# Cross-attention and a quantised feed-forward layer: weight items split while they are turned, other orders in prologue and last batch, all row sums by pairs

### What is the reference?

```python
def fp4(x):                                  # blocks of 16 along the last axis
    scale = maximum(max(abs(block)) / 6, 1e-12)
    return nearest(block / scale, [0, .5, 1, 1.5, 2, 3, 4, 6]) * sign(block) * scale

# x [8, 224, 512], ctx [8, 750, 512], 16 heads of 32, feed-forward width 1408, all float32
q, k, v = layernorm(x) @ wq.T + bq, ctx @ wk.T + bk, ctx @ wv.T + bv
x = x + softmax(q k^T / sqrt(32)) v @ wo.T + bo
y = layernorm(x)
gate, up = fp4(y) @ fp4(w_gate).T, fp4(y) @ fp4(w_up).T
out = x + fp4(silu(gate) * up) @ fp4(w_down).T
```

### What was edited?

1. Each turned item is split at once: ScalarE writes the high part, VectorE the low part (straight from PSUM), and both are stored, so that an item is 512 KB in memory and no longer 256 KB. The loads bring both parts; the splitting of weights in the last batch and in the feed-forward is gone, and PE waits for the loads alone.
2. In the last batch the low parts of 16 items are loaded after unit 1 and no longer after unit 0; the high parts of 12 items follow at the start of unit 2. In `feed_forward` SyncE issues the loads of all other parts at once, ahead of the load of the last batch's sums (`last_recips`), which stood behind 6 items before.
3. The low part of the output weight moves from GpSimd (unit 0) to VectorE (unit 1). The pieces T and K of units 1 and 2 get fixed slots. Loading and splitting of the attention's third row tile moves from the first feed-forward step to the attention's end.
4. The sums of unit 0 go by pairs too: two GpSimd additions of 448 columns in place of one of 672, and two chunks for PE in place of three.
5. Prologue: the square root's table is loaded ahead of the first norm; the order of the loads of x, of the stores of q (part of them on ScalarE's queue), of the context's low parts and of part of the key stacking is another; PE's wait for the ones stands later.

```diff
-        SUM_CHUNKS = (HALF, 2, 2, 2)
+        SUM_CHUNKS = 2
...
-LAST_SLOTS = {2: (1, 2, 3, 4), 3: (5, 6, 7, 8, 11)}
+LAST_SLOTS = {1: (1, 3, 8, 11), 2: (1, 2, 3, 4), 3: (5, 6, 7, 8, 11)}
+ITEM_SLOTS = {g: (1, 2, 5, 6, 8, 9, 11, 12, 14, 15) for g in (1, 2)}
...
+    def load_items(self, sp, w_s, k, part, dst):
+        first, end = W_GROUPS[k]
+        sp.dma_start(dst.bitcast(F32), w_s[first:end, :, part].rearrange("n p c q -> p n c q")
+                     ).then_inc(self.w_loaded[k], 16)
...
             # attend, SyncE: load_late(g)
                 if g == 0:
                     sp.wait_ge(recips_stored, 16)
                     load_recips(sp, recip_s, s.att_r, 0, s.r_in)
+                elif g == 1:
+                    sp.dma_start(s.xb[:, :], x[0:P, :]).then_inc(s.x_in, 16)
+                    sp.dma_start(s.bo[:, :], bo[None, :].to_broadcast((P, D))).then_inc(s.bo_loaded, 16)
                     sp.wait_ge(v_ready, NCH * B)
                     for k in range(EARLY_GROUPS):
-                        sp.dma_start(s.early_items(first, end).bitcast(F32),
-                                     w_s[first:end].rearrange("n p c q -> p n c q")
-                                     ).then_inc(s.w_loaded[k], 16)
+                        s.load_items(sp, w_s, k, 1, s.early_items(*W_GROUPS[k]))
...
                     if last and g == 0:
                         load_early()
+                    elif last and g == 2:
+                        sp.wait_ge(scores_done, v[g]["scores"])
+                        for k in range(EARLY_GROUPS - 1):
+                            s.load_items(sp, w_s, k, 0, s.kept_hi[:, W_GROUPS[k][0]:W_GROUPS[k][1]])
...
             # attend, GpSimd, unit 0
-                    half_sums(b, h)
-                    if last and h >= 2:
-                        for c in (2 * h - 4, 2 * h - 3):
-                            pool.wait_ge(wo_hi_ready, c + 1)
-                            nc.gpsimd.tensor_tensor(s.wo_lo[:, c, :], s.wo_raw[:, c, :], ...)
+                    pair_sums(b, 0, h)
...
             # attend, VectorE
+            def turned_item_lo(b, k, bank):
+                dve.wait_ge(wT_hi_ready, b * W_BATCH + (k + 1))
+                nc.vector.tensor_tensor(w_T[:, k % 2, 1],
+                                        side_banks[bank][:, :].rearrange("p (c q) -> p c q", c=KC),
+                                        w_T[:, k % 2, 0].bitcast(F32), ALU.subtract).then_inc(wT_ready, 1)
...
             # feed_forward, SyncE
-            for k in range(EARLY_GROUPS, GU_GROUPS):
+            s.load_items(sp, w_s, EARLY_GROUPS - 1, 0, hi_items(*W_GROUPS[EARLY_GROUPS - 1]))
+            for k in range(EARLY_GROUPS, len(W_GROUPS)):
                 load_weights(k)                      # now both parts
             for k in range(2):
                 sp.wait_ge(s.att_stored[k], 32 * UNITS // 2)
             sp.dma_start(last_recips[:, :], sums_s[:, EARLY_SUMS:]...).then_inc(last_sums_in, 16)
...
             # feed_forward, VectorE, step(i, par)
-                if number(i) and i == 0:
-                    split_weights(range(GU_GROUPS, GU_GROUPS + 2))
...
-                if number(i) and i == -1:
-                    split_weights(range(EARLY_GROUPS, GU_GROUPS))
...
                 if number(i) and i == -1:
                     dve.wait_ge(last_sums_in, 16)
                     nc.vector.reciprocal(last_recips[:, :], last_recips[:, :]).then_inc(last_recips_ready, 1)
...
             # prepare, SyncE and ScalarE
+            nc.scalar.activation(first_root[:, :], eps[:, :], ACT.Sqrt)
...
+                    if b == B - 1 and g >= G - 2:
+                        act.wait_ge(q_hi_ready, G * b + g + 1)
+                        store_q(act, b, 0, 0 if g == G - 2 else g, g + 1)
...
             # attend, TensorE: first keys stand ahead of this wait now
-            pe.wait_ge(const_ready, 1)
...
+            pe.wait_ge(const_ready, 1)
             turn_maxima(0)
```

More of the change, by code:

```diff
@@ L52 @@
 EARLY_GROUPS, EARLY_ITEMS = 4, 16
-KEPT_ITEMS = 11
+KEPT_ITEMS = 12
 EPS = 1e-5
@@ L361, in prepare, with store_q @@
         q_done, q_hi_ready, q_lo_ready = sem("q_done"), sem("q_hi_ready"), sem("q_lo_ready")
-        item_loaded, item_T, item_copied = sem("item_loaded0"), sem("item_T0"), sem("item_copied0")
+        item_loaded, item_T = sem("item_loaded0"), sem("item_T0")
+        item_hi_ready, item_lo_ready = sem("item_hi_ready0"), sem("item_lo_ready0")
         first_ctx_loaded = sem("first_ctx_loaded")
         block = ctx.enter_context(nc.Block())
+        def store_q(eng, b, part, first, end):
+            eng.dma_start(q_s[part, b, first * P:end * P].rearrange("(g p) q -> p g q", p=P),
+                          (qst_hi, qst_lo)[part][:, b % 2, first:end].bitcast(F32)
+                          ).then_inc(q_stored[b % 2], 16)
         @block.sync
@@ L386, in _ @@
             for b in range(B):
-                if b + X_SLOTS < B:
+                if 5 <= b + X_SLOTS < B:
                     load_x(b + X_SLOTS)
                 if b == B - 1:
[L390 to L399, removed]
+                    sp.wait_ge(item_lo_ready, 1)
+                    for part, t in enumerate((item_hi, item_lo)):
+                        sp.dma_start(w_s[0, :, part], t.bitcast(F32)).then_inc(item_stored, 16)
+                for first, end in [(0, G)] if b < B - 1 else [(0, G - 1), (G - 1, G)]:
+                    sp.wait_ge(q_lo_ready, G * b + end)
+                    store_q(sp, b, 1, first, end)
+                    if b < B - 1:
+                        store_q(sp, b, 0, first, end)
         @block.gpsimd
@@ L530, in _ @@
                     x_lo(b + 1)
+                if b == B - 1:
+                    for c in range(2):
+                        dve.wait_ge(ctx_hi_ready, c + 1)
+                        nc.vector.tensor_tensor(ctx_lo[:, c, :], ctx_raw[:, c, :],
+                                                ctx_hi[:, c, :].bitcast(F32), ALU.subtract
+                                                ).then_inc(ctx_lo_dve, 1)
+                if b == B - 1:
+                    dve.wait_ge(item_hi_ready, 1)
+                    nc.vector.tensor_tensor(item_lo, w_bank[:, :].rearrange("p (c q) -> p c q", c=KC),
+                                            item_hi.bitcast(F32), ALU.subtract).then_inc(item_lo_ready, 1)
                 for g in range(G):
@@ L541, in _ @@
                     quant.codes(dve, 0, item[:, :], 512)
[L542 to L545, removed]
         @block.tensor
@@ L638, in unit_plan @@
                 plan.append(main[end])
-            if last and g >= 2:
-                plan += [fill for n, fill in enumerate(fills) if slot == LAST_SLOTS[g][n]]
+            slots_of = (LAST_SLOTS if last else ITEM_SLOTS).get(g)
+            if slots_of:
+                plan += [fill for n, fill in enumerate(fills) if slot == slots_of[n]]
             else:
@@ L757, in attend, with stack_k @@
         block = ctx.enter_context(nc.Block())
+        def stack_k(eng, g, heads=range(HG), by_head=None):
+            for j in heads:
+                for r, part in enumerate((kT_hi, kT_hi, kT_lo)):
+                    eng.dma_start(kstack(g)[r * DK:(r + 1) * DK, j, :].bitcast(F32),
+                                  part[j * DK:(j + 1) * DK, g % 2, :].bitcast(F32)
+                                  ).then_inc(by_head[j] if by_head else k_stacked[g], 16)
         @block.sync
@@ L824, in load_late @@
                     sp.dma_start(s.bo[:, :], bo[None, :].to_broadcast((P, D))).then_inc(s.bo_loaded, 16)
+                    sp.wait_ge(v_ready, NCH * B)
+                    for k in range(EARLY_GROUPS):
+                        s.load_items(sp, w_s, k, 1, s.early_items(*W_GROUPS[k]))
                 elif g == 2:
@@ L849, in _ @@
                 sp.wait_ge(k_split, 2 * V + 2)
-                stack_k(V, first_k_stacked if V == 0 else None)
+                if V == 0:
+                    stack_k(sp, V, by_head=first_k_stacked)
+                else:
+                    stack_k(sp, V, range(2, HG) if V == 1 else range(HG))
             def batch(b, last):
@@ L1014, in output_weights_hi @@
                 nc.scalar.activation(s.wo_hi[:, c, :], s.wo_raw[:, c, :], ACT.Copy).then_inc(wo_hi_ready, 1)
[L1016 to L1023, removed]
             act.wait_ge(bk_loaded, 16)
             for V in range(AHEAD):
+                if V == 2:
+                    act.wait_ge(k_split, 4)
+                    stack_k(act, 1, range(2))
                 if V >= 2:
@@ L1091, in batch @@
                             row_of_maxima(b * G + (g + 1))
-                        elif op == "head" and last and g >= 2:
-                            weight_hi(g - 2, at[0])
                     if last and g == 2:
@@ L1137, in last_sums, with output_weights_lo @@
                                             ).then_inc(last_sum_ready, 1)
-            def split_weights(k):
-                first, end = W_GROUPS[k]
```

(65 more changed lines are left out.)

115 lines of the change are left out of this document (44 added, 71 removed).

### What does the profiler show before the change?

How to read it: one execution, slowest core, us unless ns; L and a number is a source line. 1 busy time by engine, 2 the same in 40 slices (tenths; PEclk the granted TensorE clock), 3 DMA queues, 4 the chain that set the end, 5 groups by cost and what they waited for, 6 DMA issues and landing times. The chain is left out here.

```text
span 1100.9 us, 21119 instructions
## 1 busy us (share of the span) xinstructions
PE 1043.5 (95%) x7196; PEld 881.5 (80%) x7196; DVE 718.0 (65%) x1066; ACT 510.3 (46%) x931; POOL 560.4 (51%) x440
## 2 busy tenths in 40 slices
PE   6987999999999999999999967889999999999996
PEld 5986888888888888888888845677888888888885
DVE  6936667667666676685765746687666666666643
ACT  4532654655656546556565436552333333333321
POOL 3331665665757657657576477454344444444211
PEclk9998999999999999999999988899999999999998
DMA  8576256265372652644726552521111111111000
GB/s 289 193 210 171 79 164 171 67 172 145 104 206 81 173 159 75 170 140 114 207 66 175 157 205 68 182 72 58 58 59 58 57 57 57 57 57 57 29 20 29
DMA packets 93213, 128.49 MB, mean 117 GB/s; under 512 B 13680, under 2 KB 52976, under 8 KB 93168
## 3 DMA queue, kind: packets, MB, share of 16 engines
q1 hardware_dynamic: 93168, 127.90, 39.8%
HBM read 63.53 MB, written 27.23 MB: 82 GB/s over the span
## 5 line engine op out<-in xcount | busy, mean ns | idle before, releaser
L1122 DVE TENSOR_REDUCE mx<-max_banks 112x1 f32<-112x752 f32 x256 | 231.6, 935 | 95.5 <-PE max_banks L1243 95.5
L1051 ACT ACTIVATE probs<-score_bank 125x448 f32<-125x448 f32 x384 | 203.4, 542 | 85.1 <-PE score_bank L1264 81.7
L934 POOL TENSOR_TENSOR half_sum<-probs 125x448 f32<-125x448 f32 x95 | 109.6, 1154 | 76.1 <-ACT probs L1051 75.5
L938 POOL TENSOR_TENSOR half_sum<-half_sum,probs 125x448 f32<-125x448 f32 x95 | 109.2, 1150 | 9.2 <-ACT probs L1051 0.4
L282 POOL TENSOR_TENSOR code_h<-raw_buf,ninv_h 128x1408 f32<-128x1408 f32 x14 | 37.8, 2697 | 123.2 <-DVE ninv_h L274 123.2
L229 PE MATMUL side_bank<-ctx_buf,early_w 128*128 128x376 f32 (+1 forms) x256 | 89.5, 350 | 3.3 <-POOL ones L911 3.3
L231 PE MATMUL side_bank<-ctx_buf,early_w 128*128 128x376 f32 (+1 forms) x256 | 86.7, 339 | 0.0
L230 PE MATMUL side_bank<-ctx_buf,early_w 128*128 128x376 f32 (+1 forms) x256 | 86.6, 338 | 0.0
L229 PE MATMUL side_bank<-early_w,ctx_buf 128*125 128x512 f32 (+1 forms) x200 | 80.7, 404 | 2.1 <-DVE att_lo L171 2.1
L1409 PE MATMUL side_bank<-probs,v_sb 125*32 125x224 f32 x1536 | 82.6, 365 | 0.0
L1264 PEld LDWEIGHTS score_bank<-qstack,ks_buf 98*125 98x125 f32 x384 | 69.2, 190 | 16.2 <-ACT probs L1051 7.7
(11 more groups left out here) (163 smaller groups left out, 2673.8 us busy)
## 6 DMA issues: line engine op xcount, KB each, us to landing
raw_buf<-ctxT SPq DMA_DIRECT2D x8, 1500.0 KB, 7.3
ks_buf<-kT_hi SPq DMA_DIRECT2D x128, 93.8 KB, 2.2
late_kstack<-kT_hi SPq DMA_DIRECT2D x128, 93.8 KB, 2.2
qstack<-q_s SPq DMA_DIRECT2D x96, 112.0 KB, 2.4
wt<-w_items SPq DMA_DIRECT2D x8, 1024.0 KB, 6.2
w_s<-w_T SPq DMA_DIRECT2D x32, 256.0 KB, 2.1
ks_buf<-kT_lo SPq DMA_DIRECT2D x64, 93.8 KB, 2.2
late_kstack<-kT_lo SPq DMA_DIRECT2D x64, 93.8 KB, 2.2
```

The costliest lines, as they stand in the source:

```text
L934: nc.gpsimd.tensor_tensor(two, probs[:, h, 0:2 * SQ], probs[:, h, 2 * SQ:4 * SQ], ALU.add).then_inc(pool_added, 1)
L938: nc.gpsimd.tensor_tensor(two, two, probs[:, h, 4 * SQ:6 * SQ], ALU.add).then_inc(sums_ready, 1)
L1051: nc.scalar.activation(probs[:, h, 2 * cp * SQ:2 * (cp + 1) * SQ], score_banks[(HALF * h + cp) % 2][0:CH, 0:2 * SQ], ACT.Exp, scale=SCORE_ ...
L1122: nc.vector.reduce_max(mx[:, 2 * h + t:2 * h + t + 1], max_banks[0:QT, t, :, 0:KH], AX.XY).then_inc(max_ready, 1)
```

### How long did it take before?

| what | before |
|---|---|
| median of three runs | 1105.78 us |
| the profiled execution: its own time, its span | 1102.66 us, 1100.9 us |
| TensorE (PE) busy | 1043.5 us, 95% |
| VectorE, ScalarE, GpSimd busy | 718.0, 510.3, 560.4 us |
| PE busy in 0 to 70 us | 54.63 of 70 us, granted clock 1.00 |
| PE busy in 180 to 580 us | 399.6 of 400 us, granted clock 1.00 |
| PE busy in 630 to 680 us (last batch) | 38.56 of 50 us, granted clock 0.86 |
| PE busy in 680 to 700 us (its last unit) | 12.27 of 20 us, granted clock 0.83 |
| PE busy in 720 to 800 us (first tiles of the feed-forward) | 75.34 of 80 us, granted clock 0.96 |
| PE busy in 800 to 1000 us | 200.00 of 200 us, granted clock 1.00 |

### Did it help?

Slower: a run takes 3.2% more time than it did.

The kernel became slower: 1140.51 us median of four runs (1139.97 to 1141.15) against 1105.47 us, the median of four runs of the kernel before; the ratio is 1.0321, with a 95% interval of 1.0303 to 1.0339. The profiled execution took 1141.15 us with a span of 1139.4 us, 38.5 us more than the span before.

What follows compares the result with a forecast made beforehand. It took PE's own work and its gaps in prologue, last batch and first feed-forward tiles as the bound: 2.5 + 9 - 4 + 9 - 6 + 6, about 16 us, less 3; 1093 us, range 1083 to 1103.

Steps and rivals of the forecast that it cites:

- its first: From 180 to 580 us PE is busy without a gap, so work moved between other engines costs nothing there.
- The way to end slower that the prediction named: Load queues stall PE some 12 us in unit 3, 17 in first tile, gaps besides: 1112 us; slower 0.09.
- eight times 0.3 us less: Unit 0, PE: one of three sum chunks per batch goes, 0.3 us eight times, about 2.5 us gained.
- 3 us for PSUM banks held longer: Units 1 and 2: low parts hold side banks longer, 3 us lost.
- 9 us gained, as the stores of turned items no longer stand behind a load of 16 items: Last batch: load after the stores gives about 7 us; clock and GpSimd's lighter unit 0 give 2 more.
- 4 us lost to the loads that come later: Last batch: unit 3's row of maxima and second row tile queue behind 28 items, 7.3 MB, 23 us; 4 us lost.
- 9 us gained, by the splitting of weights that is gone: Feed-forward: the 5.82 us split, the 3.7 us wait for hT_lo and a slower clock there go; about 9 us.
- 6 lost, by the load of the last sums behind 38 parts of items: Feed-forward: last sums land behind 10 MB, over 30 us; VectorE waits before the first hidden tile; 6 us back.
- foreseen as 6 us: Prologue: 3.3 us wait for the ones goes; table load and reordered transfers give some 3 us; 6 us gained.

Runs made afterwards that it cites:

- the five other kernels: Changed kernel with one GpSimd addition in unit 0, 1118.94 us; later context split, 1126.59; no low parts, 1134.77; one addition without low parts, 1104.55; one addition, even slots, 1122.18.

### Why was the prediction wrong?

The prediction said 1093 us and faster, within 1083 to 1103; the kernel took 1140.5 us and was slower by 3.2%. The step that failed is its first: it read that TensorE (PE) is busy without a gap from 180 to 580 us, and concluded that work moved between the other engines costs nothing there. It cost some 38.5 us in the first seven of the eight batches of the attention (from 4.1 us ahead after the first unit to 34.4 us behind at the end of the seventh batch). The main cause is a second addition per head on GpSimd, for the sums of the softmax, in the first of a batch's four units: this unit, unit 0, went from 30.1 to 33.7 us, 22.9 us over six batches. Units 1 and 2 lost another 15.8 us, most of it to the new low parts of the weight items on VectorE.

Without these two the forecast would have failed as well: with the second addition and the low parts both left out the kernel took 1104.6 us, against 1104.0 for the kernel before, since the last batch and the feed-forward did not give what was forecast. The way to end slower that the prediction named was another: PE standing 12 and 17 us behind two queues of loads, 1112 us in all. These waits came to 6.5 and 12.4 us, and the loss in the ordinary batches has nothing to do with them.

**The sums by pairs.** The prediction counted only TensorE's side: eight times 0.3 us less (its own rows, 1.31 and 0.93 us, differ by 0.38, so 3.0 us and not 2.5). TensorE's chunk did go (1.32 to 0.96 us), but the second GpSimd addition per head made unit 0 longer by 3.6 us. With one addition of 448 columns per head in unit 0, and two more terms on TensorE in exchange, unit 0 took 30.44 us and no longer 33.7, and the kernel 1118.9 us. With the pairs alone put into the kernel before, unit 0 took 33.7 us and the kernel 1132.3 us. So it is shown from both sides. GpSimd was 51% busy over the span, but at the end of unit 0 its order was tight: values of the last item, then the sum, and TensorE needs the sum. Before, that sum was done at 272.82 us in the third batch, and PE began its sum matmuls at 273.13 us: 0.31 us of slack, where two additions of 1.14 us take 0.6 us more than the one of 1.64 us that they replace.

**Why the addition cost so much more than that.** An addition of 448 columns takes 1.14 us on GpSimd, and the first one for the last head took 3.46: it ran beside VectorE's subtraction of the context's low part, both operands of which lie in SBUF, the memory on the chip, and ended 1.0 us after it. With the subtraction held back until the sums were made, the same addition took 1.16 us, unit 0 31.4 us and the kernel 1126.6 us. It is this neighbourhood, not GpSimd's load, that makes 2.3 of the 3.6 us. The Trainium skill, "SBUF — State Buffer", section "Who interferes with whom", says that a VectorE instruction with two SBUF inputs contends with a GpSimd instruction that reads SBUF, the one that is issued second standing until the other has finished, and that a reduction on VectorE does not contend. The trace agrees that the two contend, by the 3.46 and 1.16 us, and on the reduction: beside VectorE's maxima (0.93 us each, read from PSUM, where TensorE leaves its results) the addition kept its 1.16 us. Which of the two stands it does not show so: the record of the addition that stood begins first. Another 0.96 us per unit 0 goes to the quantiser's last step on VectorE, also with both operands in SBUF, which took 1.52 us beside GpSimd's extra addition and 0.69 before; the low part of the row of maxima stands behind it, and PE waits for that. With one addition per head that step took 0.69 us again and the gap was gone: PE was busy for all of unit 0.

**The low parts in units 1 and 2.** The prediction gave 3 us for PSUM banks held longer by the low parts of the turned items; units 1 and 2 lost 15.8 us. VectorE takes the low part only after up to three maxima that stand ahead of it (2.63 us), and PE waits 0.57 us for the bank. With one addition in unit 0, unit 1 took 15.33 and unit 2 15.40 us; with the low parts left out as well, 14.60 and 14.75 us. So the low part costs about 0.7 us in each, 9.6 us over seven batches. That it is its place behind the maxima, and not the low part as such, is read from the timeline; no run moved it ahead of them. With the pieces back in their even slots both units were longer still (15.53 and 15.60 us). About 2.9 of the 15.8 us are not the low part's: they went when unit 0's gap went (units 1: 110.3 to 107.4 us). Behind that gap the granted clock of unit 1 was 0.87 to 0.93 in three of the seven batches; the one at 0.87 took 16.5 us though PE had no gap in it. The last 3.2 us, 0.2 us a unit, stay without the low parts too, and no run shows their cause.

**The last batch.** The prediction saw 9 us gained, as the stores of turned items no longer stand behind a load of 16 items, and 4 us lost to the loads that come later. Units 0 and 1 gained only 3.7 us: ScalarE's wait of 6.46 us for a store became two of 1.74 and 1.71, since by the kernel's order each turned item still waits for the store of one before it, and a store is now twice as large. Unit 1 has the low parts on VectorE as well: with one addition in unit 0 it took 20.76 us in the last batch, and 17.35 us with the low parts left out too. Units 2 and 3 lost 5.6 us; the queue behind the loads was read rightly (PE waits 6.5 us for the row of maxima). The whole batch is 1.9 us longer.

**The feed-forward.** 9 us gained, by the splitting of weights that is gone, and 6 lost, by the load of the last sums behind 38 parts of items, was forecast; it is 2.2 us longer, and 2.9 to 3.4 us in the five other kernels that have this part of the change. The mechanism was right on both sides: the split of the weights and most of the wait for hT_lo went (4.2 to 0.5 us), and VectorE stood 11.73 us for the load of the last sums, behind loads that ran at 387 GB/s (an estimate from 10 MB at that rate: some 25 us). What was mis-sized is the loss: PE stood 12.39 us; the granted clock was 0.55 in the 10 us from 770 us on and 0.77 in the 10 us after them. No run moved that load.

**The prologue** was foreseen as 6 us and gave 4.1 by the end of the first unit 0. In the five other kernels with this prologue it gave 2.3 to 5.9 us, in one profiled execution each, so the forecast was of the right size.

### What carries over to other kernels?

A busy matrix engine says that the others keep up, not by how much: before adding an operation to an engine that is half idle, look in the timeline at the end of each unit for the chain that the matrix engine meets there, and measure the slack of that chain (here it was 0.3 us, while GpSimd was idle for half the span). An operation placed on GpSimd should be costed beside what VectorE does at that moment: where both had their operands in SBUF at once, 1.14 us on GpSimd became 3.46, or 0.69 us on VectorE became 1.52. And an operand that holds a PSUM bank is released only when its engine's order comes to it: here 0.68 us of work stood behind 2.63 us of maxima.

### What did the runs show of the hardware that was not expected?

An addition on GpSimd whose record began 0.7 us ahead of VectorE's subtraction still ended 1.0 us after it (275.49 us with 3.46 us, against 276.20 us with 1.77). In the same unit the same addition for the head before began 0.74 us ahead of a quantiser's step on VectorE, also with both operands in SBUF, and there VectorE stood: the addition took 1.15 us, and the step 0.96 us in place of 0.69 (271.14 and 271.88 us). In the kernel before, VectorE's subtractions began 0.55 us ahead of the end of GpSimd's sum, and took 2.19 us for two in place of 1.77. So either engine can be the one that stands, with records that begin alike, and what decides it is open. The Trainium skill, "SBUF — State Buffer", section "Who interferes with whom", says that the order of issue decides which of the two stands; the recorded starts here do not show it so.

The clock lost time where nothing waited: with the low parts gone but the gap of unit 0 left in, unit 1 of the third batch was busy for all of its 15.50 us at a clock of 0.92, and with the gap gone as well it took 14.60 us at 1.00. In the first of these the clock was at 0.50, the lower of its two levels (1.2 GHz), from 282 to 284 us, after PE had stood 2.58 us up to 280.6 us. So a gap of 2.6 us was paid for again in the next unit, by 0.9 us. It was not paid each time: of the six batches with this gap, unit 1 ran at a lower clock in three in the changed kernel, in four with the pairs alone, and in all six without the low parts. Why not in all is open.
